# Two-stage attention kernel: input stage over four engines, operand rows through memory from GpSimd, constant products on TensorE

**Profiler page.** How to read it: one execution, slowest core, us unless ns; L and a number is a source line. 1 busy time by engine, 2 the same in 40 slices (tenths; PEclk the granted TensorE clock), 3 DMA queues, 4 the chain that set the end, 5 groups by cost and what they waited for, 6 DMA issues and landing times. The chain is left out here.

```text
span 682.6 us, 18268 instructions; the slowest of 8 cores (672.3 to 682.6 us)
## 1 busy us (share of the span) xinstructions
PE 582.4 (85%) x7375; PEld 331.7 (49%) x7395; DVE 494.4 (72%) x673; ACT 425.7 (62%) x909; POOL 241.4 (35%) x280
## 2 busy tenths in 40 slices
PE   3669999999999872689999998879999999989873
PEld 2412333434334231236666666646666666665562
DVE  4667577777777416587888876798888888888733
ACT  6303467676666760247777777767777777777553
POOL 4018265445341400243334432444244334334410
PEclk9655699999999995689999999999999999999987
DMA  5754061222110000011123211331133133110110
GB/s 122 182 131 108 16 140 32 79 73 63 32 33 2 1 1 0 0 32 33 33 55 106 69 30 32 114 86 34 33 118 86 33 115 93 30 34 10 33 34 9
DMA packets 30672, 38.67 MB, mean 57 GB/s; under 512 B 7134, under 2 KB 20860, under 8 KB 30588
## 3 DMA queue, kind: packets, MB, share of 16 engines
q1 hardware_dynamic: 26892, 35.40, 19.4%
q0 software_dynamic: 3120, 1.83, 1.9%
q10 hardware_dynamic: 576, 0.26, 0.1%
HBM read 24.70 MB, written 2.88 MB: 40 GB/s over the span
## 5 line engine op out<-in xcount | busy, mean ns | idle before, releaser
L850 ACT ACTIVATE arena<-bank 128x464 f32<-128x464 f32 (+3 forms) x256 | 121.7, 527 | 87.9 <-PE bank L1024 60.5
L1340 DVE TENSOR_REDUCE arena<-bank 128x1 f32<-128x1024 f32 (+3 forms) x128 | 138.2, 1120 | 41.0 <-PE bank L1007 27.8
L748 POOL TENSOR_TENSOR arena<-arena 128x1024 f32<-128x1024 f32 x41 | 96.7, 2358 | 96.1 <-DVE arena L1430 95.8
L1005 PE MATMUL bank<-arena 73*128 73x512 bf16 (+3 forms) x256 | 80.6, 402 | 13.6 <-DVE arena L1340 6.7
L1093 PE MATMUL bank<-wqk,arena 128*128 128x512 f32 x164 | 85.3, 647 | 3.9 <-issue 3.7
L1024 PE MATMUL bank<-arena 76*128 76x464 bf16 (+3 forms) x256 | 81.3, 363 | 1.5 <-ACT arena L850 1.5
L762 POOL TENSOR_TENSOR arena<-arena 128x1024 f32<-128x1024 f32 x20 | 38.1, 1906 | 118.1 <-DVE arena L1455 118.1
L1133 PE MATMUL bank<-ident,arena 128*128 128x128 f32 (+2 forms) x488 | 62.9, 272 | 17.2 <-DVE arena L1441 10.9
L1133 PEld LDWEIGHTS bank<-ident,arena 128*128 128x128 f32 (+2 forms) x488 | 50.8, 144 | 39.7 <-DVE arena L1441 24.9
L1441 DVE TENSOR_TENSOR arena<-arena 128x1024 f32<-128x1024 f32 x41 | 50.1, 1221 | 23.6 <-ACT arena L869 13.9
L1040 PE MATMUL bank<-arena 128*9 128x464 f32 (+3 forms) x512 | 64.6, 546 | 0.4 <-ACT arena L850 0.4
(11 more groups left out here) (159 smaller groups left out, 950.5 us busy)
## 6 DMA issues: line engine op xcount, KB each, us to landing
arena<-arena SPq DMA_DIRECT2D x150, 64.0 KB, 2.0
wqk<-in_L_ffn_Wqkv SPq DMA_DIRECT2D x12, 512.0 KB, 4.1
arena<-kx SPq DMA_DIRECT2D x48, 96.0 KB
wv<-in_L_ffn_Wqkv SPq DMA_DIRECT2D x6, 512.0 KB, 5.4
wo<-in_L_ffn_Wo SPq DMA_DIRECT2D x24, 128.0 KB, 3.0
w<-in_L_ffn_W SPq DMA_DIRECT2D x6, 341.0 KB, 3.0
kx<-table_room SPq DMA_DIRECT2D x4, 384.0 KB, 3.6
qx<-table_room SPq DMA_DIRECT2D x3, 384.0 KB, 3.7
```

What stands on the lines that cost most here:

```text
L748: gp.tensor_tensor(qkr[:, s], qkr[:, s], rots[:, s], ALU.add).then_inc(done, 1)
L850: act.activation(ring[:, n % 8, lo:TQ], bank[:, 4 + n % 3, lo:TQ], ACT.Exp, scale=SCALE1).then_inc(exp_done, 1)
L1005: last = mm(bank[:, b, 0:n], qst[0:MASKED, g, h, P * t:P * t + P], kst[0:MASKED, g, 2 * c + j, h, 0:n], start=True, stop=True)
L1340: ve.tensor_reduce(pmax[:, u % 2, t, c:c + 1], src, AX.X, ALU.max).then_inc(piece_read, 1)
```

**Starting point.**

- median of 3 runs: 684.77 us (683.64 to 688.21)
- profiled execution, slowest core (4): span 682.6 us
- profiled execution, fastest core (2): span 672.3 us
- mean granted clock, core 4 and core 2: 0.923 and 0.944
- PE, DVE, ACT, POOL busy: 582.4, 494.4, 425.7, 241.4 us
- HBM read, written: 24.70 MB, 2.88 MB

**Computes.**

```python
x = L0_attn_x                                       # (1, 2048, 128) f32
# stage 1: causal attention over all 2048 rows, 16 heads of width 8
q, k, v = (split_heads(ln(x) @ W + b) for W, b in ((Wq, bq), (Wk, bk), (Wv, bv)))
att = softmax(where(tril, q @ k.T / sqrt(8), -inf))
x = x + ln((att @ v) @ Wo + bo)
# stage 2: six layers, 16 heads of width 64, windows of 32 rows
y = ln(x)
for i in range(6):
    y = attn_layer(shift_tokens(y), Wqkv[i], q_scale[i], k_scale[i], Wo[i]) + y
    y = ffn_layer(shift_tokens(y), ln_g[i], ln_b[i], W1[i], b1[i], W2[i], b2[i]) + y
x = x + ln(y)
```

**Modification.** VectorE takes mean and variance of a block by its statistics instructions, in place of a sum on VectorE and four squares on ScalarE. The split of keys and queries in three parts was three operations on VectorE; now ScalarE makes the first and the middle part, VectorE the rest after the first, GpSimd the lowest part of all blocks but the last. The bias of the values is added on GpSimd behind the copy. The order of the projections on TensorE is another: the values come late. The parts are written by GpSimd's queue, the queries' once and not three times over; three reads with a broadcast take the place of one. TensorE multiplies a constant tile of ones 14 times at the start, and twice ahead of each piece for the maxima from the third to the last before the first scores; the results are not used.

```diff
+DENSE_FIRST = 14
...
         x = sb("x", [P, NT, C])
...
             def stack_q(g):
-                src = qx.rearrange("i j (d h) t -> (i j d) (h t)", h=H1)[:, PER_GROUP * TQ * g:PER_GROUP * TQ * (g + 1)]
-                sp.dma_start(qst[0:ROWS, g].rearrange("p h t -> p (h t)"), src).then_inc(stack_late[g], 16)
...
-            def write_k(b):
-                sp.wait_ge(k_first_ready, b + 1)
-                sp.wait_ge(k_parts_ready, 2 * b + 2)
-                sp.dma_start(kx[NB - 1 - b].rearrange("j p t -> p j t"), parts_k[b]).then_inc(k_parts_out[b], 16)
-            for i in range(3):
-                if i:
-                    sp.wait_ge(q_parts_ready, i)
-                else:
-                    sp.wait_ge(q_first_ready, 1)
-                sp.dma_start(qx[i].rearrange("j p t -> p j t"),
-                             parts_q[i].unsqueeze(1).to_broadcast([P, 3, TQ])).then_inc(q_parts_out, 16)
-            write_k(0)
-            sp.wait_ge(q_parts_out, 48)
-            stack_q(0)
-            for b in range(NB):
-                if b + 1 < NB:
-                    write_k(b + 1)
-                sp.wait_ge(k_parts_out[b], 16)
-                stack_k(0, b)
+                cols = slice(TQ * PER_GROUP * g, TQ * PER_GROUP * (g + 1))
+                for i in range(3):
+                    src = qx[i].rearrange("(d h) t -> d (h t)", h=H1)[:, cols].unsqueeze(0).to_broadcast([3, D1, cols.stop - cols.start])
+                    sp.dma_start(qst[24 * i:24 * i + 24, g].rearrange("p h t -> p (h t)"), src).then_inc(
+                        stack_late[g], 16)
...
+            sp.wait_ge(q_parts_out, 16)
+            stack_q(0)
+            for b in range(NB):
+                sp.wait_ge(k_parts_out[b], 16)
+                stack_k(0, b)
             stacks(1)
...
+            def low_part_k(b):
+                gp.wait_ge(k_mid_ready, b + 1)
+                gp.tensor_tensor(parts_k[b][:, 2], raw_k[:, b % 2], parts_k[b][:, 1], ALU.subtract).then_inc(k_low_ready, 1)
+            def write_k(b):
+                gp.wait_ge(k_first_ready, b + 1)
+                if b < NB - 1:
+                    gp.wait_ge(k_low_ready, b + 1)
+                else:
+                    gp.wait_ge(k_mid_ready, NB)
+                    gp.wait_ge(k_last_low, 1)
+                gp.dma_start(kx[NB - 1 - b].rearrange("j p t -> p j t"), parts_k[b]).then_inc(k_parts_out[b], 16)
+            def write_q():
+                gp.wait_ge(q_first_ready, 1)
+                gp.wait_ge(q_low_ready, 1)
+                gp.dma_start(qx.rearrange("i p t -> p i t"), parts_q).then_inc(q_parts_out, 16)
+            def values_with_bias(b):
+                gp.wait_ge(v_first_read, b + 1)
+                v = vaug[:, KT0 - 4 * b:NT - 4 * b, :, 0:D1]
+                bias = b_vo[:, 0:1, :].rearrange("p o (h d) -> p o h d", h=H1).to_broadcast([P, 4, H1, D1])
+                gp.tensor_tensor(v, v, bias, ALU.add).then_inc(vaug_ready, 1)
+            def low_part_q():
+                gp.wait_ge(q_mid_ready, 1)
+                gp.tensor_tensor(parts_q[:, 2], raw_q, parts_q[:, 1], ALU.subtract).then_inc(q_low_ready, 1)
...
+            low_part_k(0)
+            low_part_q()
+            write_q()
+            write_k(0)
+            low_part_k(1)
+            write_k(1)
+            low_part_k(2)
+            write_k(2)
+            write_k(3)
+            gp.wait_ge(b_v_in, 16)
+            for b in range(NB):
+                values_with_bias(b)
...
-                for j in range(4):
-                    act.activation(zsq[:, j], x[:, 4 * n + j, :], ACT.Square, bias=stat[:, 1, 4 * n + j:4 * n + j + 1],
-                                   accum_out=stat[:, 3, 4 * n + j:4 * n + j + 1]).then_inc(x_square, 1)
-                act.wait_ge(x_square, 4 * b + 4)
-                act.activation(stat[:, 5, c], stat[:, 3, c], ACT.Ln, bias=eps_x[:, 0:1], scale=1.0 / C).then_inc(x_log, 1)
+                act.wait_ge(x_mean, 4 * b + 4)
+                act.activation(stat[:, 5, c], spread[:, c, 1], ACT.Ln, bias=eps_x[:, 0:1]).then_inc(x_log, 1)
                 act.wait_ge(x_log, b + 1)
                 act.activation(stat[:, 2, c], stat[:, 5, c], ACT.Exp, scale=-0.5).then_inc(x_rstd, 1)
...
+            def first_part_k(b):
                 act.wait_ge(k_raw_ready, b + 1)
-                wait(act, k_parts_ready, 2 * (b - 1))
                 act.activation(parts_k[b][:, 0], bank[:, 2 + b % 2, :], ACT.Identity, bias=b_qk[:, 1:2]).then_inc(k_first_ready, 1)
-                act.activation(raw_k[:, b % 2], bank[:, 2 + b % 2, :], ACT.Identity, bias=b_qk[:, 1:2]).then_inc(k_raw_read, 1)
...
+            def middle_part_k(b):
+                act.wait_ge(k_raw_read, b + 1)
+                act.activation(parts_k[b][:, 1], raw_k[:, b % 2], ACT.Copy).then_inc(k_mid_ready, 1)
+            def values_in(b):
+                n = NB - 1 - b
+                act.wait_ge(v_ready, b + 1)
+                act.activation(vaug[:, 4 * n:4 * n + 4, :, 0:D1], bank[:, V_BANK[b], :].rearrange("p (t h d) -> p t h d", t=4, h=H1),
+                               ACT.Copy).then_inc(v_first_read, 1)
...
             spread_of(1)
             copy_turned(0)
             spread_of(2)
-            copy_projected(0)
+            act.wait_ge(b_qk_in, 32)
+            first_part_k(0)
             copy_turned(1)
             spread_of(3)
-            copy_projected(1)
+            middle_part_k(0)
+            first_part_q()
             copy_turned(2)
-            copy_projected(2)
+            middle_part_q()
+            first_part_k(1)
             copy_turned(3)
-            copy_projected(3)
+            middle_part_k(1)
+            first_part_k(2)
+            middle_part_k(2)
+            first_part_k(3)
+            middle_part_k(3)
+            for b in range(NB):
+                values_in(b)
...
+            def dense(to):
+                return mm(bank[:, to, :], dense_in[:, 0:P], dense_in, start=True, stop=True)
+            pe.wait_ge(dense_ready, 1)
+            for _ in range(DENSE_FIRST):
+                last = dense(7)
+            last.then_inc(dense_done, 1)
...
+            turn_input(0)
+            pe.wait_ge(w_qk_in, 32)
+            project_input_k(0)
+            turn_input(1)
+            mm(bank[:, 4, :], w_in[:, 0, :], xnT[:, turned_cols(0)], start=True, stop=True).then_inc(q_raw_ready, 1)
+            turn_input(2)
+            project_input_k(1)
+            turn_input(3)
+            project_input_k(2)
+            pe.wait_ge(w_v_in, 16)
+            project_input_v(0)
+            project_input_k(3)
+            project_input_v(1)
+            pe.wait_ge(q_raw_read, 1)
+            project_input_v(2)
+            pe.wait_ge(v_first_read, 1)
+            project_input_v(3)
...
+            for n, item in enumerate(order):
                 what, g, *i = item
+                if what == "max" and n < LEAD + len(pieces()) and n >= 2:
+                    dense(6)
+                    dense(6)
...
-            def split(raw, parts, ready, before):
-                step(ve.tensor_tensor(raw, raw, parts[0], ALU.subtract))
-                ve.tensor_copy(parts[1], raw).then_inc(ready, 1)
-                ve.wait_ge(ready, before + 1)
-                ve.tensor_tensor(parts[2], raw, parts[1], ALU.subtract).then_inc(ready, 1)
...
+            ve.memset(dense_in, 1.0).then_inc(dense_ready, 1)
+            ve.memset(vaug[:, :, :, D1:D1 + 1], 1.0).then_inc(ones_ready, 1)
...
                 ve.wait_ge(x_in[b], 16)
-                step(ve.tensor_reduce(stat[:, 0, c], x[:, c, :], AX.X, ALU.add))
-                ve.tensor_scalar(stat[:, 1, c], stat[:, 0, c], -1.0 / C, None, ALU.mult).then_inc(x_mean, 1)
+                for t in range(4 * n, 4 * n + 4):
+                    ve.bn_stats(stats[:, t], x[:, t, :]).then_inc(x_stats, 1)
+                ve.wait_ge(x_stats, 4 * b + 4)
+                for t in range(4 * n, 4 * n + 4):
+                    ve.bn_aggr(spread[:, t], stats[:, t]).then_inc(x_mean, 1)
...
+            def rest_of_q():
+                ve.wait_ge(q_first_ready, 1)
+                ve.scalar_tensor_tensor(out=raw_q, in0=bank[:, 4, :], scalar=b_qk[:, 0:1], in1=parts_q[:, 0],
+                                        op0=ALU.add, op1=ALU.subtract).then_inc(q_raw_read, 1)
...
+            def rest_of_k(b):
+                ve.wait_ge(k_first_ready, b + 1)
+                wait(ve, k_low_ready, b - 1)
+                ve.scalar_tensor_tensor(out=raw_k[:, b % 2], in0=bank[:, 2 + b % 2, :], scalar=b_qk[:, 1:2], in1=parts_k[b][:, 0],
+                                        op0=ALU.add, op1=ALU.subtract).then_inc(k_raw_read, 1)
...
             mean_of(0)
+            normalised_input(0)
             mean_of(1)
-            normalised_input(0)
             mean_of(2)
             normalised_input(1)
             mean_of(3)
-            parts_of(0)
             normalised_input(2)
-            parts_of(1)
+            rest_of_k(0)
+            rest_of_q()
```

(140 more changed lines are left out.)

**Predicted.** The prediction took the input's serial chain and TensorE's half clock to bound the stretch touched: 684.8 less 5 (input stage), 10 (raised clock) and 1 (warmer pieces and input products) gives 669 us, range 659 to 678.

**After the run.** Slower: a run takes 0.75% more time than it did.

The changed kernel takes 691.07 us (median of 14 runs, 686.05 to 701.99) beside 685.53 us for the kernel before in the same runs. The ratio is 1.0075, with a 95% interval of 1.0051 to 1.0098: slower by 5.5 us, where 16 us faster was forecast.

A forecast was written before the change was run, and what follows sets the result against it.

The forecast's parts named there:

- the 1 us for warmer pieces: Before the first scores: warmer pieces and input products on TensorE add perhaps 1 us of gain.
- everything behind it would keep the gain: Behind stage 1: all is bound by TensorE or ordered after stage 1, so the gain stays to the end, 669 us.
- The term for stage 2: Stage 2: no term of its own in the sum; the gain was to stay to the end.
- 5 us net at the first scores: Input stage: last write 6 to 7 us earlier, less a little given back, leaves 5 us net at the first scores.
- a little: Input stage: slower writes from GpSimd and 15 reads in a row give a little back, leaving 5 us net.
- The constant products would raise the clock: TensorE's waits before the scores: about 20 multiplications raise the clock by the first scores, a gain of 10 us.
- The 22 us at half clock: TensorE from 56.28 to 78 us: 11 us of work at full clock, so about 12 us when raised.
- The strongest way to a slower time: Stage 1: products leave the clock low and cost 20 x 0.47 us, GpSimd takes back 3 of 5 us; about 691 us.
- its other half: Input stage, within the slower case: GpSimd's low parts and writes take back 3 of the 5 us gained.

The follow-up runs named there:

- the realigned kernel: The changed kernel whole, with 170 further idle instructions, 60 at TensorE's wait for the first operand rows and 110 between the stages: 687.68 us, ratio 1.0037.

**Why the prediction was wrong.**

The main cause of the slower time is code that nobody edited. The change makes TensorE's program 86 instructions longer ahead of stage 2, and stage 2 (the six layers, in which no line was edited) goes from 400.8 to 407.1 us, means of eight cores. TensorE now stops in the middle of two runs of small products, for 3.4 us together, and each stop ends 2.3 to 2.9 us after a packet of its own instructions began to arrive. So it had most likely run out of instructions. The kernel before, made 86 instructions longer by idle waits and otherwise untouched, took 690.86 us against 684.86, a ratio of 1.0094 (1.0056 to 1.0133), with 407.3 us in stage 2 and the same stops at the same products (1.4 and 2.2 us on core 2). The changed kernel with 170 more instructions, so that stage 2 stands at its old place in a block of 256, was back at 402.4 us in stage 2 and at 687.68 us, a ratio of 1.0037 (1.0009 to 1.0065) in place of 1.0075 (1.0051 to 1.0098). These two intervals overlap a little; the stage shows the effect more clearly than the total.

That is why the kernel is slower. That it is not faster has two more causes, and by size they weigh more. Between the forecast and the eight-core means lie 21.9 us: 6.3 in stage 2, 5.8 at the first scores (5 earlier forecast, 0.8 later measured) and 9.8 from there to the end of stage 1 (11 forecast, with the 1 us for warmer pieces counted here; 1.2 measured).

The Trainium skill, in "Runtime: NRT & Kernel Launch", section "Instruction fetch mechanics", says that instructions come in blocks of 16 KiB, 256 instructions, fetched ahead, and that the cost of crossing a block is mostly hidden. The trace agrees on the block (59 packets, 0.97 MB), and for most blocks on the cost. It differs at the two stops, of 1.1 to 2.4 us each, and the measurement decides.

Point by point:

- *The forecast summed stage 1 alone and held that everything behind it would keep the gain (685 - 5 - 10 - 1 = 669 us).* This is the step that turned the sign. The term for stage 2 was taken as 0 and measured +6.3 us. Aligned on stage 2's start, the two stops, 3.4 us together, put the changed kernel's layers 4.4 us behind. The rest fits the clock: in the 140 us around them TensorE was at 0.50 for 6.4 us in place of 2.6, with a fall behind a stop on seven of eight cores. Another 1.9 us are lost behind the last layer's projections, and 1.7 us in the realigned kernel as well. There too the clock differs: from the last projection on, TensorE was at 0.50 for 5.7 us before the change, 10.5 us in the changed kernel and 11.4 us realigned. Over the eight cores of all eight kernels the length of this end follows that time (correlation 0.96), at about 0.3 us for each microsecond at 0.50, which gives 1.5 and 1.7 us. No run changed the clock there alone.
- *The input stage would give 5 us net at the first scores.* The part on the compute engines nearly held: the last write of keys was issued 5.6 us earlier (25.6 for 31.2 us, means), where 6 to 7 were forecast. The step that failed is what was given back: "a little" was all of it and more. The last write landed at 34.2 us, before at 34.3, so the last reads for the first group of heads were issued at 35.0 us, before 35.1. And they no longer set the pace. The first pieces, which need only the keys that are written first, started at 36.2 us in place of 33.1, though the last of their reads was issued at 27.7 in place of 28.5: on every core of the changed kernel TensorE waited for these reads, until 8.5 us after that issue in place of 4.6. The pieces of the keys read last stand behind them in order, and began at 42.6 us in place of 40.5. With the writes back on SyncE's queue the same reads were issued at 31.6 us, and the first pieces started 3.9 us later; a write took 5.5 us to land on core 2, in place of 6.3 from GpSimd's queue and 3.5 before the change, and the first scores came 1 us earlier. This fits reads and writes that share the transfer engines, each slower while the other is moving, so that an earlier issue brings no earlier landing. No run isolates it, and what the finer pattern of the queries' reads adds stays open.
- *The constant products would raise the clock, for 10 us.* The mechanism was right: between the first piece and the first scores the clock was at 0.50 for 5.6 us in place of 21.2. The size was wrong, by the largest miss of the sum. (There were 28 products in the waits, not about 20.) The 22 us at half clock behind the first scores were read on core 4, the slowest; the mean of eight cores was 12.7 us, with 8 us on core 0. In the changed kernel it is still 5.1 us, because on four cores the clock fell again after the products had ended, on core 2, the slowest, for 20.5 us from 56.0 on. And a microsecond at half clock costs less than half of one: before the change cores 4 and 0 differ by 15 us of it and by 6.6 us between first and last scores. Stage 1 ended at 244.6, 243.6 and 247.8 us in three kernels with the products, and at 246.6 and 247.1 in two without. That is about 1.5 us for them, inside the scatter (a fourth kernel with them, its writes on SyncE, ended stage 1 at 249.0 us in an execution in which two cores were at a granted clock of 0.81 there), and with the input stage's loss the end of stage 1 stays at the 245.0 us of before.
- *The strongest way to a slower time, 691 us, was that the products fail to raise the clock.* That the time came out near this number is luck: the clock rose, and the pieces lost nothing to the products (from the first piece to the first scores 19.4 us with them, 19.5 without). Only its other half came, that GpSimd's low parts and writes take back part of the input stage's gain, and it was larger, 5.8 us where 3 were named.

What stays open: why the fetch comes late. A layer's weights move at 354 GB/s just ahead of the first stop, and the longest interval between fetches grows from 11.5 to 12.8 us to 17.3 to 20.6 us over the cores. But the same weights come ahead of the same products in the kernel before, which does not stop, and no run kept the position and took the weights away. The changed kernel without its products, two instructions longer than the kernel before, has no stop in the runs of small products and still takes 405.5 us in stage 2, 2.9 us of the difference behind the last projections. TensorE was at 0.50 for 14.8 us there, which by the 0.3 us above is worth 2.7 us more than the 5.7 us of before. So the position decides whether the two large stops come, and the clock at the end accounts for most of what remains. Why TensorE is at 0.50 longer there in all seven other kernels (9.5 to 14.8 us in the mean) stays open; each is one profiled execution, and before the change the cores range from 0 to 15 us.

**What to carry to other kernels.**

When an edit changes how many instructions an engine executes, compare the stages that were not edited, over all cores, before its effect is judged. If an unedited stage has moved and its engine waits for "issue" inside a run of equal instructions, pad the program by idle instructions in a wait that has room and measure again. Count a transfer by when it lands and not by when it is issued. A term of a sum that is read on the slowest core may be that core's own luck; where every core's trace is there, take the mean and the spread.

**What the runs showed of the hardware that was not expected.**

- 86 instructions that do nothing, placed in a wait, cost 6.0 us of 685 by where they move the code behind them. In place they cost nothing: 24.2 us between the stages with and without. Another 84 at the same place cost 6 us, as they no longer fitted the wait.
- The clock, once raised by the constant products, was lost on core 2 with TensorE busy for 3.29 of 4 us and then 3.65 of 4, and stayed at 0.50 for 20.5 us in which TensorE had no idle time.
- From the last projection to TensorE's end took 36.3 and 36.5 us on two cores that were never at 0.50 there, and 40.4 us on one that was for 15.0 us (the kernel before).
- The last write of keys, issued 5.6 us earlier, landed 0.1 us earlier.
- Writes of 384 KB landed in 3.5 us (median on core 2) before the change, in 5.5 us from the same queue with the reads of the queries split in three, and in 6.3 us from GpSimd's queue. The slowest of them took 8.3 us.
